# Query and key scratch in the order group, element, head, and stacks loaded by fewer transfers

## The edit

The scratch is ordered by row, group of heads, (half of the queries,) part, element, head, token, so that the four heads of one element follow each other; the columns of the weights, the biases and the rotary tables are permuted to match (QK). A wide stack is then one key transfer and one query transfer for each half, each with 72 destination rows: the queries repeat the same 24 source rows three times (a step of 0), the keys shift by one part at each repeat (a step of 1). A narrow stack is filled by 24 transfers in place of 42 with two halves. The first group of a layer, which is loaded inside the projection, keeps its pieces. The query stores of the later heads are split by half: 6 for 3 in the projection and 11 for 8 in all at each arrival, with the arrival's transfers spaced by 0.65 for 0.9 in the planned order.

```diff
+QK = np.array([(GH * g + h) * DH + d for g in range(NG) for d in range(DH) for h in range(GH)])
...
-        l0 += [("l0_w" + n, w), ("l0_w" + n + "s", w[:, SWAP])]
+        l0 += [("l0_w" + n, w[:, QK]), ("l0_w" + n + "s", w[:, SWAP[QK]])]
...
-WIDE = Stack([(0, 0, 3), (0, 1, 3), (0, 2, 3)], 1, [slice(64, 128)])
-NARROW = Stack([(0, 0, 2), (0, 1, 3), (0, 2, 2)], 2, [slice(32, 64), slice(96, 128)])
+WIDE = Stack([(0, 0, 3), (0, 1, 3), (0, 2, 3)], [(0, 3, 3, 0, 1)], 1, [slice(64, 128)])
+NARROW = Stack([(0, 1, 3), (0, 0, 2), (0, 2, 2)], [(0, 3, 1, 1, 0), (0, 2, 2, 0, 2)], 2, [slice(32, 64), slice(96, 128)])
...
+def repeated(block, step, reps, count, heads, width):
+
+    return bass.AP(tensor=block.tensor, offset=block.offset, ap=[[step * DH * GH * width, reps], [GH * width, DH * count], [1, heads * width]])
+
+
 def load_stack(net, sp, g, landed):
-    n, h = divmod(GH * g, NH)
-    for rows, heads, a, k in net.form.pieces(h):
-        for i in range(net.halves):
-            sp.dma_start(net.qs[g % net.stacks][rows, i, :, :],
-                         net.q_scr[n, heads, a, :, i * HALF:(i + 1) * HALF].rearrange("h a d t -> (a d) h t")).then_inc(landed, 16)
-        sp.dma_start(net.ks[g % net.stacks][rows, :, :], net.k_scr[n, heads, k].rearrange("h a d t -> (a d) h t")).then_inc(landed, 16)
+    n, gg = divmod(g, NG)
+    form, qs, ks = net.form, net.qs[g % net.stacks], net.ks[g % net.stacks]
+    for e in range(form.groups):
+        row, h = 64 * e, e * form.wide
+        for a, count, reps, k, step in form.copies:
+            rows = slice(row, row + DH * count * reps)
+            for i in range(net.halves):
+                sp.dma_start(qs[rows, i, :, :], repeated(net.q_scr[n, gg, i, a, 0, h, 0:1], 0, reps, count, form.wide, HALF)).then_inc(landed, 16)
+            sp.dma_start(ks[rows, :, :], repeated(net.k_scr[n, gg, k, 0, h, 0:1], step, reps, count, form.wide, T)).then_inc(landed, 16)
+            row += DH * count * reps
...
     def transfers(self, sp):    # Projection
...
         for a in range(3):
             sp.wait_ge(S[("p1", "p2", "p3")[a]], 4)
-            sp.dma_start(net.q_scr[0, GH:NH, a], part[0][others, a, :]).then_inc(S["stored"], 16)
+            for i in range(2):
+                sp.dma_start(net.q_scr[0, 1:NG, i, a].rearrange("g d h t -> g (d h) t"), part[0][others, a, i * HALF:(i + 1) * HALF]).then_inc(S["stored"], 16)
...
     def transfers(self, sp):    # Arrival
-        for n in range(8):
-            yield self.maxima[5] + 2.6 + 0.9 * n
+        for n in range(11):
+            yield self.maxima[5] + 2.6 + 0.65 * n
...
-        net.q_scr = nc.dram_tensor("q_scr", [B, NH, 3, DH, T], BF16, kind="Internal").ap()
-        net.k_scr = nc.dram_tensor("k_scr", [B, NH, 5, DH, T], BF16, kind="Internal").ap()
+        net.q_scr = nc.dram_tensor("q_scr", [B, NG, 2, 3, DH, GH, HALF], BF16, kind="Internal").ap()
+        net.k_scr = nc.dram_tensor("k_scr", [B, NG, 5, DH, GH, T], BF16, kind="Internal").ap()
```

More of the change, by code:

```diff
@@ L99, in weights_of @@
            ("l0_mu_r", cols(g["L0_ffn_mu_r"])), ("l0_mu_k", cols(g["L0_ffn_mu_k"]))]
-    l1 = [("l1_w" + n, g["L1_attn_W" + n]) for n in "qkvo"]
-    l1 += [("l1_bq", cols(g["L1_attn_bq"])), ("l1_bk", cols(g["L1_attn_bk"])),
+    l1 = [("l1_w" + n, g["L1_attn_W" + n][:, QK] if n in "qk" else g["L1_attn_W" + n]) for n in "qkvo"]
+    l1 += [("l1_bq", cols(g["L1_attn_bq"][QK])), ("l1_bk", cols(g["L1_attn_bk"][QK])),
            ("l1_bv", row(g["L1_attn_bv"])), ("l1_bo", row(g["L1_attn_bo"])),
@@ L109, in weights_of @@
         w, b = g["L2_attn_W" + n], g["L2_attn_b" + n]
-        l2 += [("l2_w" + n, w), ("l2_w" + n + "s", w[:, SWAP]), ("l2_b" + n, cols(b)), ("l2_b" + n + "s", cols(b[SWAP]))]
+        l2 += [("l2_w" + n, w[:, QK]), ("l2_w" + n + "s", w[:, SWAP[QK]]), ("l2_b" + n, cols(b[QK])), ("l2_b" + n + "s", cols(b[SWAP[QK]]))]
     l2 += [("l2_wv", g["L2_attn_Wv"]), ("l2_wo", g["L2_attn_Wo"]),
@@ L162, in constants @@
     sign = np.where(np.arange(C) % 2 == 0, -1.0, 1.0)[:, None]
-    parts += [("rope_cos", np.cos(ang)), ("rope_sin", sign * np.sin(ang))]
+    parts += [("rope_cos", np.cos(ang)[QK]), ("rope_sin", (sign * np.sin(ang))[QK])]
     near = (k >= q % 64) & (k <= q % 64 + 64)
@@ L337, with __init__ @@
 class Stack:
-    def __init__(self, runs, groups, ones):
-        self.runs, self.groups, self.ones = runs, groups, ones
+    def __init__(self, runs, copies, groups, ones):
+        self.runs, self.copies, self.groups, self.ones = runs, copies, groups, ones
         self.wide = GH // groups
@@ L351, in loads, with pieces @@
     def loads(self, halves):
-        return (1 + halves) * len(self.runs) * self.groups + (3 * GH if self.apart else 0)
+        return (1 + halves) * len(self.copies) * self.groups + ((1 + halves) * GH if self.apart else 0)
     def lane(self, h):
         return 64 * (h // self.wide), h % self.wide
-    def pieces(self, h0):
+    def pieces(self):
         for e in range(self.groups):
@@ L362, in pieces @@
             for a, k, n in self.runs:
-                yield slice(row, row + DH * n), slice(h0 + e * self.wide, h0 + (e + 1) * self.wide), slice(a, a + n), slice(k, k + n)
+                yield slice(row, row + DH * n), slice(e * self.wide, (e + 1) * self.wide), slice(a, a + n), slice(k, k + n)
                 row += DH * n
-WIDE = Stack([(0, 0, 3), (0, 1, 3), (0, 2, 3)], 1, [slice(64, 128)])
-NARROW = Stack([(0, 0, 2), (0, 1, 3), (0, 2, 2)], 2, [slice(32, 64), slice(96, 128)])
+WIDE = Stack([(0, 0, 3), (0, 1, 3), (0, 2, 3)], [(0, 3, 3, 0, 1)], 1, [slice(64, 128)])
+NARROW = Stack([(0, 1, 3), (0, 0, 2), (0, 2, 2)], [(0, 3, 1, 1, 0), (0, 2, 2, 0, 2)], 2, [slice(32, 64), slice(96, 128)])
 @contextmanager
@@ L398 @@
 SMALL = 5000
+def repeated(block, step, reps, count, heads, width):
+    return bass.AP(tensor=block.tensor, offset=block.offset, ap=[[step * DH * GH * width, reps], [GH * width, DH * count], [1, heads * width]])
 def load_stack(net, sp, g, landed):
-    n, h = divmod(GH * g, NH)
-    for rows, heads, a, k in net.form.pieces(h):
-        for i in range(net.halves):
-            sp.dma_start(net.qs[g % net.stacks][rows, i, :, :],
-                         net.q_scr[n, heads, a, :, i * HALF:(i + 1) * HALF].rearrange("h a d t -> (a d) h t")).then_inc(landed, 16)
-        sp.dma_start(net.ks[g % net.stacks][rows, :, :], net.k_scr[n, heads, k].rearrange("h a d t -> (a d) h t")).then_inc(landed, 16)
-    if net.form.apart:
+    n, gg = divmod(g, NG)
[8 more added lines that the diff above has]
+            row += DH * count * reps
+    if form.apart:
         load_apart(net, sp, g, landed)
 def load_apart(net, sp, g, landed):
-    n, h0 = divmod(GH * g, NH)
+    n, gg = divmod(g, NG)
     for h in range(GH):
@@ L418, in load_apart @@
         row += 2 * DH * lane
-        sp.dma_start(net.kx[row:row + 2 * DH, g % net.stacks, lane, :], net.k_scr[n, h0 + h, 1:3].rearrange("a d t -> (a d) t")).then_inc(landed, 16)
-        for i in range(2):
-            sp.dma_start(net.qx[row + DH * i:row + DH * (i + 1), g % net.stacks, :], net.q_scr[n, h0 + h, 2, :, 0:net.halves * HALF]).then_inc(landed, 16)
+        sp.dma_start(net.kx[row:row + 2 * DH, g % net.stacks, lane, :], net.k_scr[n, gg, 1:3, :, h, :].rearrange("a d t -> (a d) t")).then_inc(landed, 16)
+        for i in range(net.halves):
+            sp.dma_start(net.qx[row:row + 2 * DH, g % net.stacks, i * HALF:(i + 1) * HALF],
+                         repeated(net.q_scr[n, gg, i, 2, 0, h, 0:1], 0, 2, 1, 1, HALF)).then_inc(landed, 16)
 class Projection:
@@ L545, in gpsimd @@
             pool.wait_ge(S["k_others"], 16 * 5)
-            pool.wait_ge(S["stored"], 16 * 3)
+            pool.wait_ge(S["stored"], 16 * 6)
             pool.wait_ge(S["v_ready"], 2)
@@ L562, in store_queries @@
         queue.wait_ge(S[("p1", "p2", "p3")[a]], 2 * i + 2)
-        queue.dma_start(net.q_scr[0, 0:GH, a, :, cs], self.part[0][0:GH * DH, a, cs]).then_inc(S[("q_first", "q_second")[i]], 16)
+        queue.dma_start(net.q_scr[0, 0, i, a].rearrange("d h t -> (d h) t"), self.part[0][0:GH * DH, a, cs]).then_inc(S[("q_first", "q_second")[i]], 16)
     def load_queries(self, queue, i):
@@ L569, in load_queries @@
         queue.wait_ge(S["ones"], self.ones)
-        for rows, heads, a, _ in net.form.pieces(0):
+        for rows, heads, a, _ in net.form.pieces():
             queue.dma_start(net.qs[0][rows, i, :, :],
-                            net.q_scr[0, heads, a, :, cs].rearrange("h a d t -> (a d) h t")).then_inc(S[("first", "second")[i]], 16)
+                            net.q_scr[0, 0, i, a, :, heads, :].rearrange("a d h t -> (a d) h t")).then_inc(S[("first", "second")[i]], 16)
     def keys(self, sp, i):
@@ L582, in keys @@
             for a in range(p, 5, 3):
-                sp.dma_start(net.k_scr[0, 0:GH, a, :, cs], self.part[1][0:GH * DH, p, cs]).then_inc(stored, 16)
```

(25 more changed lines are left out.)

## What the kernel has to compute

```python
# layer 0: rotary positions, a causal band of 250 keys
q, k = _apply_rope(q, k)
scores = jnp.einsum('bhtd,bhsd->bhts', q, k) * D ** (-0.5)
scores = jnp.where((delta >= 0) & (delta < CONTEXT), scores, jnp.finfo(scores.dtype).min)
attn = jax.nn.softmax(scores, axis=-1)
# layer 1: causal, no rotary positions, with biases
scores = jnp.where(tril, jnp.einsum('bhqd,bhkd->bhqk', Q, K), -1e9) / jnp.sqrt(D_HEAD)
# layer 2: all keys, rotary positions
q = q * (1.0 / jnp.sqrt(jnp.float32(hd)))
scores = jnp.einsum('bhqd,bhkd->bhqk', q, k)
```

## Baseline

| | before |
|---|---|
| time, median of 3 runs | 1823.65 us (1816.38 to 1825.64) |
| the profiled execution | 1823.39 us, span 1821.6 us (core 4) |
| spans of cores 0, 2, 4, 6 | 1807.8, 1536.0, 1821.6, 1538.7 us |
| TensorE busy | 1436.0 us (79%) |
| VectorE busy | 1082.4 us (59%) |
| ScalarE busy | 886.4 us (49%) |
| GpSimd busy | 444.2 us (24%) |
| DMA | 62,377 packets, 86.04 MB, mean 47 GB/s |
| queue of SyncE and ScalarE's transfers (q1) | 60,160 packets, 81.21 MB, 17.2% of 16 engines' span |

### Profiler output for the unedited kernel

The page is one execution under the profiler, slowest core; times in us unless marked ns, Lnnn a source line. Parts: engine busy times, 40 slices in busy tenths (PEclk is TensorE's granted clock), DMA queues, the critical chain, the costliest instruction groups (busy, mean ns, idle before and its releaser), DMA issues. The chain is left out here.

```text
span 1821.6 us, 31371 instructions; the slowest of 8 cores (65.2 to 1821.6 us)
## 1 busy us (share of the span) xinstructions
PE 1436.0 (79%) x11149; PEld 847.4 (47%) x11197; DVE 1082.4 (59%) x2619; ACT 886.4 (49%) x2036; POOL 444.2 (24%) x586
## 2 busy tenths in 40 slices
PE   1688888777886688888888978878888637798996
PEld 0345545434543444443444445544444334566564
DVE  1867776565755755568655654365555335686674
ACT  0355565533564256455565554435555424356364
POOL 0435354342343112012110122101010001550510
PEclk9889999879997899999999998999999858899999
DMA  5312213233211210211111111310010200140130
GB/s 148 99 28 74 55 28 86 42 82 82 63 28 32 68 27 1 73 27 28 27 24 51 27 27 27 98 28 12 17 28 1 94 4 9 47 122 20 46 93 15
DMA packets 62377, 86.04 MB, mean 47 GB/s; under 512 B 13664, under 2 KB 39392, under 8 KB 60896
## 3 DMA queue, kind: packets, MB, share of 16 engines
q1 hardware_dynamic: 60160, 81.21, 17.2%
q10 hardware_dynamic: 2016, 2.36, 0.5%
HBM read 52.70 MB, written 17.30 MB: 38 GB/s over the span
## 5 line engine op out<-in xcount | busy, mean ns | idle before, releaser
L1298 ACT ACTIVATE prob<-ps_st 128x384 f32<-128x384 f32 (+3 forms) x1184 | 466.0, 446 | 589.2 <-PE ps_st L1211 525.8
L1331 DVE TENSOR_REDUCE mhalf<-mx 128x1 f32<-128x384 f32 (+3 forms) x868 | 498.4, 617 | 294.4 <-PE mx L1272 251.9
L1269 PE MATMUL mx<-ks,qs 125*128 125x384 bf16 (+3 forms) x1088 | 321.6, 335 | 120.3 <-DVE g_tok L1917 53.4
L1391 POOL TENSOR_SCALAR_AFFINE_SELECT prob<-prob 128x512 f32<-128x512 f32 (+2 forms) x332 | 203.9, 626 | 769.5 <-ACT prob L1298 769.5
L1211 PE MATMUL ps_st<-qs,ks 128*128 128x384 bf16 (+3 forms) x1136 | 290.9, 310 | 33.1 <-ACT prob L1298 23.0
L1197 PE MATMUL ps_o<-prob,vst 128*32 128x128 f32 (+3 forms) x2784 | 232.2, 420 | 4.6 <-POOL prob L1391 3.3
L1269 PEld LDWEIGHTS mx<-ks,qs 125*128 125x128 bf16 x1088 | 108.8, 101 | 250.5 <-issue 76.8
L1211 PEld LDWEIGHTS ps_st<-qs,ks 128*128 128x128 bf16 x1184 | 106.6, 100 | 129.1 <-ACT prob L1298 72.2
L1975 PE MATMUL mx<-stream 128*128 128x128 f32 x1024 | 144.7, 285 | 6.3 <-DVE g_tok L1917 3.6
L1975 PEld LDWEIGHTS mx<-stream 128*128 128x128 f32 x1024 | 132.6, 196 | 34.3 <-issue 28.4
L1948 PE MATMUL mx<-xn_ch,stream 128*128 128x512 f32 x256 | 116.9, 601 | 3.5 <-ACT stream L1934 3.2
(11 more groups left out here) (403 smaller groups left out, 2062.0 us busy)
## 6 DMA issues: line engine op xcount, KB each, us to landing
qs<-q_scr SPq DMA_DIRECT2D x186, 96.0 KB
ks<-k_scr SPq DMA_DIRECT2D x90, 192.0 KB
lkt<-o SPq DMA_DIRECT2D x64, 64.0 KB, 2.0
k_scr<-stream SPq DMA_DIRECT2D x15, 256.0 KB, 3.3
k_scr<-part SPq DMA_DIRECT2D x15, 256.0 KB, 4.5
stream<-stream SPq DMA_DIRECT2D x3, 1025.0 KB, 9.0
lve<-lv SPq DMA_DIRECT2D x6, 512.0 KB, 4.8
qs<-neg SPq DMA_DIRECT2D x168, 4.0 KB, 1.8
```

What stands on the lines that cost most here:

```text
L1269: last = nc.tensor.matmul(bank[:, j * w:(j + 1) * w], qs[g % net.stacks][row:row + R, hf, lane, (t - 4 * hf) * P:(t - 4 * hf + 1) * P], ks ...
L1298: nc.scalar.activation(prob[:, b % PROBS, h, 0:q1 - q0], ps_st[:, u % 3, 0:q1 - q0], ACT.Exp, scale=scale).then_inc(S["exped"], 1)
L1331: nc.vector.tensor_reduce(mhalf[:, e % 2, h0:h0 + heads, t - 4 * hf, part], bank[:, 0:heads * (k1 - k0)].rearrange("p (n w) -> p n w", n=h ...
L1391: nc.gpsimd.affine_select(some, some, [[0, GH], [step, z - a]], ALU.is_ge, 0.0, base=base + step * a, channel_multiplier=-step).then_inc(S ...
```

## Forecast, written ahead of the run

In-order TensorE was taken to be bound by waits for key stacks: 19 loads without slack, 8 us later each, make 152 us; less a tenth absorbed, +137 us gives 1960 us, range 1800 to 2080.

## Measured

The edit cost 11.9% of the run time.

The changed kernel takes 2037.16 us (2034.93 to 2039.43) against 1820.38 us: the ratio is 1.1189, 95% interval 1.1152 to 1.1226. It is slower by 217 us.

What follows compares the result with a forecast made beforehand.

Steps and rivals of the forecast that it cites:

- The direction: Whole kernel: slower, 1960 us expected; chances faster 0.20, same 0.04, slower 0.76.
- the main cause: Stack loads: outermost source count 3 (the repeats), where it was 24 rows, would leave three of 16 DMA engines.
- The length of a load: Stack load: 1,180 KB take 15 us at 26 GB/s an engine, about 17.5 with issue and landing, some 8 more than now.
- the saving in issuing: Stack load in the queue: six of nine issues removed, about 2.2 us of 3.65 us.
- tight loads: Nineteen stack loads without slack, 15 in the first layer and four in the second: 19 x 8 = 152 us.
- the absorption: TensorE's added waits for stacks: a tenth may be absorbed, leaving +137 us of 152 us.
- the extra stores: Stores at an arrival: 11 for 8, claimed to be off the path.
- The other side: Stack loads: over 12 engines, long runs land in about 6 us, most of 41.9 us goes, 1795 us; chance of faster 0.20.

## Looking back

### Why the prediction was right, and where it was not

- **The direction and the main cause were right.** The kernel became slower by 217 us, mainly because the new loads are carried by three of the 16 DMA engines. It was foreseen from the count of outermost rows: loads of 24 rows had shown 0.78 of the engines, near 12 of 16, and the new source begins with 3 repeats. The trace after has 0.19 in a load at 80 GB/s. With the loads alone put back to nine transfers of 24 rows the kernel took 1870.4 us, so the loads are 167 us of the loss; and with the loads put back and every store cut to 32 rows, writing the same 24 source rows as 3 by 8 took it from 1850.9 to 2018.1 us. The Trainium skill (DMA: Bandwidth & Descriptors, "Why a DMA increments its semaphore by 16 and not by 1") has the number of engines as the largest one up to 16 that divides both sides' slowest dimension; 0.19 to 0.20, 0.25 to 0.26 and 0.69 to 0.78 for counts of 3, 4 and 24 agree with it.
- **The length of a load was right.** A stack was forecast to be usable 17.5 us after its first issue; it took 17.8 us for the first one and 17.2 to 19.1 us for all but one of the 19 that TensorE waits for (23.1 us): three engines did move 80 GB/s, 27 each. A smaller term was off: the saving in issuing, put at about 2.2 us, was 1.4 us, as three issues took 2.26 us where nine had taken 3.65 us.
- **The number of tight loads was right, the absorption was not.** Nineteen loads were named as having no slack, 15 in the first layer and four in the second, and the trace after has 19 waits for a stack, in these places: 208.5 us where it was 41.9. That is 8.8 us more for each, where 8 was forecast. The forecast took a tenth off (152 to 137 us), as if other work would fill in. The total shows no such gain: putting the loads back was worth 167 us. In one such load no matmul ran from 104 to 114 us, and the pauses lowered TensorE's granted clock as well (0.928 to 0.884), so that the same matmuls took 25.6 us longer.
- **The step that failed: the extra stores were taken to be off the path.** They cost 46 us (1870.4 us with the loads put back, against 1824.5 us for the kernel before). Only their count was looked at (11 for 8 at an arrival), not their shape: the destination now begins with the groups, 3 or 4, where it began with 12 or 16 heads, and the stores run at 0.20 and 0.26 of the engines, three and four of 16. The negated maxima, which the next scores need, wait in the same queue behind them: six query stores hold it for 12.55 us where three took 2.32 us, and the last of the maxima then lands 5.0 us after its issue. TensorE stood idle for 14.1 us at the first of these places. Cutting the stores to 32 rows brought 20 of the 46 us back (1850.9 us); it shortened the landing to 1.7 us, but its 33 stores for eight still held the queue for 15.3 us. Of the 77 us between the forecast of 1960 us and the 2037 us measured, these stores are 46, and the loads, worth 167 us for a forecast of 137, are 30.
- **The other side was weaker than thought.** As its strongest rival the prediction had it that, spread over 12 engines after all, the long runs would land a stack in about 6 us, for 1795 us. With both the loads and the stores put right the load still took 9.0 us at 148 GB/s, and the wait for stacks was 41.5 us, as before. So the repaired order gains nothing here. By our estimate from that rate, moving the 1,180 KB takes 8.0 of the 9.0 us, so fewer issues alone could not have saved much more than 1 us a load.

### What to carry to other kernels

Before merging transfers, write down the outermost count of both sides of each one, loads and stores, after dimensions are merged: it decided here how many engines moved the data (3, 4 or 12 of 16), and that was worth 167 us, far more than the 1.4 us of issuing saved in each load. Read the DMA share of a window in which one kind of transfer runs alone, and read beside it how fast the queue issues. Query stores at a share of 0.20 with 2.1 us an issue were three engines that could not keep up; stores of 32 rows at a share of 0.26 with 0.46 us an issue, each landed in 1.6 us, were a queue that issues small transfers too slowly. A layout that makes loads contiguous can break up the stores, and stores that are issued late, or land late, delay whatever stands behind them in the queue.

### What the runs showed of the hardware that was not expected

- The rate of one engine was not the same everywhere: three engines carried 80 GB/s, 27 each, and twelve 147 to 157 GB/s, some 12 to 13 each, with runs of 4 and 8 KB as with 1 and 2 KB. Sixteen engines had shown 421 GB/s on weights in the kernel before, 26 each. What holds twelve engines back on these loads was not tried and stays open.
- Issuing a store slowed down once earlier ones were on their way on the same few engines. In the first projection the first three key stores on three engines took 0.7 us each to issue and the last two 2.0 and 1.4 us; the query stores behind them, with half the bytes, took 2.1 us each (12.55 us for six). Cut to 32 rows, a third of those bytes each, a query store took 0.46 us (8.32 us for eighteen): a third less for the same data.
- Small transfers landed late behind large ones on few engines: 4 KB of negated maxima took up to 5.0 us to land behind stores on three engines and 1.7 us behind the same stores cut to 32 rows.
